# Offsets summed in four row blocks, part of w2's low halves by TensorE, earlier statistics for chunk 2, four copies by GpSimd

### What is the reference?

```python
def _L0_xattn_ref(x, layer_idx, weight):          # per position s one 128x128 matrix
    w = weight[layer_idx]
    return jnp.einsum('bsd,sod->bso', x, w)

def _L0_ffn_ref(x, router_W, router_b, sW1, sb1, sW2, sb2, eW1, eb1, eW2, eb2):
    E, K = 15, 3
    shared = jax.nn.relu(xt @ sW1 + sb1) @ sW2 + sb2
    logits = xt @ router_W + router_b
    probs = jax.nn.softmax(logits, axis=-1)
    top_p, top_i = jax.lax.top_k(probs, K)
    ...                                             # cw[n, e]: top_p where chosen, else 0
    h = jax.nn.relu(jnp.einsum('nd,edh->neh', xt, eW1) + eb1)
    ye = jnp.einsum('neh,ehd->ned', h, eW2) + eb2
    routed = jnp.einsum('ned,ne->nd', ye, cw)
    return (shared + routed).reshape(b, l, d)

x = x + jnp.tanh(g_xattn[0]) * _L0_xattn_ref(_layernorm(x), itok_S_0_31, ctx_1024)   # x: 32 x 128 x 128
x = x + jnp.tanh(g_ffn[0]) * _L0_ffn_ref(_layernorm(x), ...)
```

### What does the change do?

The offsets are now summed with w2 as the moving operand and b1 spread into a 32 column block per expert, into four blocks of 32 rows of one bank, copied out by ScalarE, folded by one matmul with a block matrix, and split by ScalarE and VectorE. W2's low parts 8 to 15 are computed as ident x w2 - ident x w2_hi on TensorE and copied by ScalarE, not subtracted by VectorE. Chunk 2's first statistics run on VectorE beside chunk 0's gates, and its x is loaded ahead of chunk 1's matrices. Matrices 12 to 15 of chunk 1 are copied from SBUF by GpSimd, not by DMA. In the start TensorE's order is changed (transposes of chunk 0 around w1's sums) and four fillers are dropped.

```diff
-    A_2 = dict(stats1=5, means1=6, rsqrt1=7, norm1=8, transpose1=11, copy1=10, cross=12, add=13, stats2=14, rsqrt2=15)
+    A_2 = dict(rsqrt1=3, norm1=7, transpose1=10, copy1=10, cross=12, add=13, stats2=14, rsqrt2=15)
+    PICK_POOL = 12
-    W2_LO_DVE = [(6, 8), (8, 12), (12, 16)]
+    W2_LO_DVE = [(6, 8)]
+    W2_LO_PE = [(8, 12), (12, 16)]
 # SyncE
-            gather(1)
+            load_x(sp, 2)
+            gather(1, range(0, PICK_POOL))
             write_gates(0)
-            load_x(sp, 2)
 # GpSimd
+            def pick(own):
+                pool.wait_ge(ctx_copied_act, CTX_COPIES_ACT)
+                pool.wait_ge(ctx_copied_dve, CTX_COPIES_DVE)
+                for n in own:
+                    pool.tensor_copy(ctx_of_pos[1][:, n, :],
+                                     ctxT[:, bass.ds(at[n - PICK_POOL], 1), :].rearrange("p a o -> p (a o)"))\
+                        .then_inc(picked_pool, 1)
             rsqrt1(0)
+            pool.wait_ge(picked_dve, TILES)
+            pick(range(PICK_POOL, PICK_POOL + 2))
             rsqrt_first(0)
             rsqrt_first(1)
             pool.wait_ge(first_normed, 2)
+            pick(range(PICK_POOL + 2, POS))
             lo_w1(0)
 # TensorE
-            def offsets(es):
 ...
-                for e in es:
-                    mm = nc.tensor.matmul(att_bank[:, e:e + 1], w2_raw[:, e + 1, :],
-                                          b1T[:, e:e + 1], start=False, stop=e == E - 1)
+            def offsets():
 ...
+                nc.tensor.matmul(att_bank[0:BLOCK, 0:D], ident[0:NE, 0:BLOCK], b2rows[:, :], start=True, stop=False)
+                for e in range(E):
+                    q = e % Q
+                    mm = nc.tensor.matmul(att_bank[BLOCK * q:BLOCK * q + BLOCK, 0:D], off_b1[:, e, :],
+                                          w2_raw[:, e + 1, :], start=e in (1, 2, 3), stop=e >= E - Q)
+                mm.then_inc(off_summed, 1)
+            def sum_lo_w2(n):
+                a, b = W2_LO_PE[n]
+                pe.wait_ge(w2_hi_made, 3)
+                pe.wait_ge(off_ready, 1)
+                if n > 0:
+                    pe.wait_ge(w2_lo_act, n)
+                nc.tensor.matmul(att_bank[:, :], ident[:, :], w2_raw[:, a:b, :].rearrange("p e d -> p (e d)"),
+                                 start=True, stop=False)
+                nc.tensor.matmul(att_bank[:, :], neg_ident[:, :], w2_hi[:, a:b, :].rearrange("p e d -> p (e d)"),
+                                 start=False, stop=True).then_inc(w2_lo_summed, 1)
+            def fold_offsets():
+                pe.wait_ge(off_copied, 1)
+                pe.wait_ge(fold_made, 2)
+                nc.tensor.matmul(att_bank[0:3 * BLOCK, 0:D], off_fold[:, :, :].rearrange("p b j -> p (b j)"), off_sum[:, :],
+                                 start=True, stop=True).then_inc(off_folded, 1)
-            sum_lo_w1(0)
+            sum_w1(0)
+            take_w1_hi(0)
 ...
-            keep_awake(2, z[1])
-            sum_lo_w1(1)
-            transpose_first(0)
-            keep_awake(5, z[1])
-            transpose_first(1)
-            keep_awake(3, z[1])
+            keep_awake(4, z[1])
+            transpose_first(0)
+            sum_w1(1)
+            transpose_first(1)
+            take_w1_hi(1)
+            keep_awake(2, z[1])
-                    if c == 0 and 6 <= u <= 9:
-                        offsets(range(4 * (u - 6), min(4 * (u - 5), E)))
+                    if c == 0 and u == 6:
+                        offsets()
+                    if c == 0 and u == 8:
+                        fold_offsets()
+                    if c == 0 and u in (10, 11):
+                        sum_lo_w2(u - 10)
-                    if c == 0 and u == 11:
-                        transpose_offsets()
 # ScalarE
-                    if c == 0 and u == 10:
+                    if c == 0 and u == 6:
                         copy_offsets()
+                    if c == 0 and u == 8:
+                        hi_offsets()
+                    if c == 0 and u in (10, 11):
+                        copy_lo_w2(u - 10)
 # VectorE
+            nc.vector.tensor_copy(off_b1[:, :, :].rearrange("p e j -> p (e j)")[:, 0:E * (BLOCK + 1) - BLOCK:BLOCK + 1],
+                                  BIAS_BANK[:, 0:E]).then_inc(off_b1_made, 1)
             gates(0)
+            stats1(2, range(0, 2))
             copy_parts_first()
+            stats1(2, range(2, 4))
+            means1(2)
             copy_spread(0)
-                    if c == 0 and u == 8:
-                        lo_w2(1)
-                    if c == 0 and u == 12:
-                        lo_w2(2)
-                    if c == 0 and u == 10:
-                        split_offsets()
+                    if c == 0 and u == 9:
+                        lo_offsets()
```

More of the change, by code:

```diff
@@ L128, in gated_moe_block @@
         scales_in, scales = sb("scales_in", [P, 2]), sb("scales", [P, 2])
-        b1rows, b2rows, off_rows = sb("b1rows", [NE, H]), sb("b2rows", [NE, D]), sb("off_rows", [PARTS_ROWS, D], F32R)
+        b1rows, b2rows, off_rows = sb("b1rows", [NE, H]), sb("b2rows", [NE, D]), sb("off_rows", [3 * BLOCK, D], F32R)
         b1T, neg_b1T = sb("b1T", [P, NE]), sb("neg_b1T", [P, NE])
-        off_blocks = sb("off_blocks", [P, 3, BLOCK])
+        off_b1 = sb("off_b1", [P, E, BLOCK])
+        off_sum, off_fold, off_half = sb("off_sum", [P, D]), sb("off_fold", [P, 3, BLOCK]), sb("off_half", [P, 2, BLOCK])
         selector = sb("selector", [PARTS_ROWS, NE], F32R)
@@ L198, in gated_moe_block @@
              "router_split", "scales_ready"))
[L199 to L205, removed]
+        (ctx_transposed, ctx_copied_act, ctx_copied_dve, picked_act, picked_dve, picked_pool, w1_hi_made, w2_hi_made, w1_lo_summed, w1_lo_act,
+         w1_lo_pool, w2_lo_dve, w2_lo_pool, w2_lo_summed, w2_lo_act) = (sem(n) for n in
+            ("ctx_transposed", "ctx_copied_act", "ctx_copied_dve", "picked_act", "picked_dve", "picked_pool", "w1_hi_made", "w2_hi_made",
+             "w1_lo_summed", "w1_lo_act", "w1_lo_pool", "w2_lo_dve", "w2_lo_pool", "w2_lo_summed", "w2_lo_act"))
+        (biases_transposed, biases_copied, fold_made, off_b1_made, off_summed, off_copied, off_folded, off_hi, off_ready) = (
+            sem(n) for n in ("biases_transposed", "biases_copied", "fold_made", "off_b1_made", "off_summed", "off_copied",
+                             "off_folded", "off_hi", "off_ready"))
         ln1_stats, ln1_mean_var, ln1_var_eps, ln1_rstd, ln1_shift, ln1_done, xn_early = (sem(n) for n in
@@ L382, in _ @@
             pool.memset(gates_tok[:, :, :, :], 0.0).then_inc(zeros_set, 1)
-            pool.memset(off_blocks[:, :, :], 0.0).then_inc(zeros_set, 1)
+            pool.memset(off_b1[:, :, :], 0.0).then_inc(zeros_set, 1)
             pool.wait_ge(zeros_set, 1)
@@ L389, in _ @@
             pool.wait_ge(fillers_set, 3)
+            pool.tensor_tensor(off_half[:, :, :], ident[:, 0:2 * BLOCK].rearrange("p (b j) -> p b j", b=2),
+                               ident[:, 2 * BLOCK:P].rearrange("p (b j) -> p b j", b=2), ALU.add).then_inc(fold_made, 1)
+            pool.wait_ge(fold_made, 1)
+            pool.tensor_tensor(off_fold[:, :, :], off_half[:, 0:1, :].to_broadcast([P, 3, BLOCK]),
+                               off_half[:, 1:2, :].to_broadcast([P, 3, BLOCK]), ALU.add).then_inc(fold_made, 1)
             def rsqrt1(c):
@@ L443, in low @@
                                    ALU.subtract).then_inc(t_lo_made_pool, 1)
+            pool.wait_ge(idx_ready, 1)
+            at = nc.values_load_multi_w_load_instructions(
+                idx[0:1, POS + PICK_POOL:2 * POS], engines=(pool.engine,), min_val=0, max_val=NMAT - 1,
+                skip_runtime_bounds_check_because="brought into range on the chip")[1]
+            def pick(own):
[5 more added lines that the diff above has]
+                        .then_inc(picked_pool, 1)
             rsqrt1(0)
+            pool.wait_ge(picked_dve, TILES)
+            pick(range(PICK_POOL, PICK_POOL + 2))
             rsqrt_first(0)
@@ L521, in cross @@
                 if c == 1:
-                    pe.wait_ge(ctx_gathered[1], 16 * POS)
+                    pe.wait_ge(ctx_gathered[1], 16 * PICK_POOL)
+                    pe.wait_ge(picked_pool, POS - PICK_POOL)
                     pe.wait_ge(direct_copied_dve, 1)
                 else:
-                    pe.wait_ge(ctx_gathered[c % 2], 16 * POS * ((c + 1) // 2))
+                    pe.wait_ge(ctx_gathered[c % 2], 16 * (POS * ((c + 1) // 2) - (POS - PICK_POOL) * (c % 2)))
                     pe.wait_ge(x1_ready, c - 1)
                 if c == 2:
-                    pe.wait_ge(off_ready, 1)
+                    pe.wait_ge(w2_lo_act, len(W2_LO_PE))
                 if c > 2:
@@ L603, in first @@
                         pe.wait_ge(biases_copied, 2)
+                        pe.wait_ge(off_b1_made, 1)
                     if u in (a for a, b in W1_LO_POOL):
@@ L639, in second @@
```

(43 more changed lines are left out.)

### What does the profiler show before the change?

One profiled execution on the slowest core, in us unless ns is written; L12 is line 12 of the kernel. 1 busy time (PEld: TensorE's weight loads), 2 busy tenths in 40 slices (PEclk: granted clock), 3 DMA queues, 4 the chain that ended last, 5 costly groups with the idle time before them and its releaser, 6 DMA issues.

```text
span 244.9 us, 4806 instructions
## 1 busy us (share of the span) xinstructions
PE 234.6 (96%) x1343; PEld 187.3 (76%) x1343; DVE 185.7 (76%) x528; ACT 139.8 (57%) x268; POOL 161.1 (66%) x178
## 2 busy tenths in 40 slices
PE   7879999899999999999999999999999999999993
PEld 7737688578878878788778887888878878887881
DVE  3678798987889499977897689967897698745561
ACT  1486857466846873469427762579346645554431
POOL 3223857688985947596748866696459764897740
PEclk9999999999999999999999999999999999999999
DMA  6993497439773699459715952395017801880101
GB/s 191 287 312 109 123 375 224 129 95 351 225 245 88 172 388 313 115 192 385 242 55 181 415 186 63 97 388 212 3 48 289 349 7 49 276 367 0 46 1 43
DMA packets 30684, 46.74 MB, mean 191 GB/s; under 512 B 4393, under 2 KB 23114, under 8 KB 28610
## 3 DMA queue, kind: packets, MB, share of 16 engines
q1 hardware_dynamic: 30080, 46.17, 56.1%
q10 hardware_dynamic: 578, 0.26, 0.5%
HBM read 36.73 MB, written 2.34 MB: 160 GB/s over the span
## 4 chain that ended last, share of the span: by engine, by line
PE 70%; SPq 10%; DVE 7%; issue 4%; ACT 3%; DMA 2%; POOL 2%; DVEq 0%; POOLq 0%; ACTq 0%
PE z L615 9%; PE y_bank L647 9%; PE y_bank L645 9%; PE y_bank L646 9%; PE z L617 9%; PE z L616 9%; SPq L291 8%; PE y_bank L711 2%; PE att_bank L533 2%; DMA gates_all<-gates_scratch 2%; DVE t_all L1197 2%; PE att_bank L591 1%; PE flip_bank L495 1%; PE small_bank L677 1%; PE flip_bank L553 1%
## 5 line engine op out<-in xcount | busy, mean ns | idle before, releaser
L442 POOL TENSOR_TENSOR t_lo<-t_all,t_hi 128x512 fp32r<-128x512 f32 x97 | 127.0, 1320 | 49.0 <-ACT t_hi L911 48.4
L911 ACT ACTIVATE t_hi<-t_all 128x512 fp32r<-128x512 f32 x128 | 79.0, 627 | 73.4 <-DVE t_all L1197 71.9
L1197 DVE SCALAR_TENSOR_TENSOR t_all<-z,neg_b1T,gates_all 128x512 f32<-128x512 f32 x120 | 87.6, 744 | 24.5 <-PE z L617 15.0
L615 PE MATMUL z<-x_hi,w_hi 128*128 128x512 f32 x126 | 53.0, 421 | 0.2 <-ACT t_all L901 0.2
L647 PE MATMUL y_bank<-t_lo,w_hi 128*128 128x512 f32 x128 | 50.6, 395 | 0.0
L645 PE MATMUL y_bank<-t_hi,w_hi 128*128 128x512 f32 x128 | 50.5, 395 | 0.0
L646 PE MATMUL y_bank<-t_hi,w_lo 128*128 128x512 f32 x128 | 50.5, 395 | 0.0
L617 PE MATMUL z<-x_hi,w_lo 128*128 128x512 f32 x126 | 49.8, 395 | 0.0
L616 PE MATMUL z<-x_lo,w_hi 128*128 128x512 f32 x126 | 49.6, 393 | 0.0
L1206 DVE TENSOR_TENSOR t_lo<-t_all,t_hi 128x512 fp32r<-128x512 f32 x31 | 26.7, 861 | 9.1 <-ACT t_hi L911 9.1
L645 PEld LDWEIGHTS y_bank<-t_hi,w_hi 128*128 128x128 f32 x128 | 24.1, 188 | 5.8 <-ACT gates_all L886 0.4
(11 more groups left out here) (165 smaller groups left out, 267.0 us busy)
## 6 DMA issues: line engine op xcount, KB each, us to landing
gates_all<-gates_scratch SPq DMA_DIRECT2D x16, 1024.0 KB, 7.2
ctx_of_pos<-ctxT SPq DMA_DIRECT2D x112, 64.0 KB, 2.4
gates_all<-gates_scratch SPq DMA_DIRECT2D x14, 512.0 KB, 5.0
gates_all<-gates_scratch SPq DMA_DIRECT2D x8, 768.0 KB, 8.6
x_sb<-in_x SPq DMA_DIRECT2D x30, 64.0 KB, 2.1
out_dram<-out_sb SPq DMA_DIRECT2D x28, 64.0 KB, 1.7
gates_all<-in_ctx SPq DMA_DIRECT2D x3, 512.0 KB, 6.3
gates_all<-in_ctx SPq DMA_DIRECT2D x2, 256.0 KB, 7.8
```

Source lines behind the costliest of these rows:

```text
L442: pool.tensor_tensor(t_lo[n][:, :], t[n], t_hi[n][:, :].bitcast(F32), ALU.subtract).then_inc(t_lo_made_pool, 1)
L615: nc.tensor.matmul(zu, w1_hi[:, u, :], x2_hi[p][:, :], start=True, stop=False)
L911: nc.scalar.activation(t_hi[n][:, :], t[n], ACT.Copy).then_inc(t_hi_made, 1)
L1197: nc.vector.scalar_tensor_tensor(t[n], z[u % Z_BANKS][:, :], neg_b1T[:, u:u + 1], gates_all[:, u - 1, :], ALU.max, ALU.mult).then_inc(t_re ...
```

### How fast was the old version?

| | before |
|---|---|
| time, median of 3 (range) | 246.62 us (246.26 to 248.16) |
| profiled execution: time / span | 246.72 us / 244.9 us |
| PE / PEld busy | 234.6 us (96%) / 187.3 us (76%) |
| DVE / ACT / POOL busy | 185.7 us (76%) / 139.8 us (57%) / 161.1 us (66%) |
| granted TensorE clock | 1.00 in each stretch |
| PE busy in 24 to 32, 32 to 40, 40 to 48, 48 to 56 us | 7.42, 7.45, 7.70, 7.40 of 8 us |
| PE busy in 64 to 80, 80 to 120, 120 to 200 us | 16.00 of 16, 39.91 of 40, 79.95 of 80 us |

### What was expected?

TensorE was taken to bound the kernel, gapless from 57 us on. Chunk 0's steps +0.6, VectorE's relief -0.2, the start -0.4 and fewer DMA matrices -0.2 gave -0.2 us: 246.3 us, between 245.0 and 247.6 in 8 cases of 10.

### Did it help?

Run time went up by 0.92%.

The changed kernel takes 250.25 us in the median (247.74 to 252.49, 18 runs) against 247.13 us of the kernel before (246.26 to 248.65, 18 runs). The ratio is 1.0092, with a 95% interval of 1.0065 to 1.0118: slower by 0.9%. Each run also has its mean granted TensorE clock: 0.969 to 0.996 (median 0.982) for the changed kernel, and 0.988 to 1.000 for the kernel before on the chip of the first four experiments. The three slowest of the 18 runs, 252.1 us and up, are left out of the ratio; the two medians of all runs would give 1.0126.

A forecast was written before the change was run, and what follows sets the result against it.

The forecast's parts named there:

- TensorE bounds, and only the start and chunk 0 matter: Whole kernel: TensorE runs without a gap from 57 us on, so only the start and chunk 0's steps move the end.
- The narrow offset matmuls: Chunk 0's steps: 32 narrow instructions save 1.8 us, some 1.2 us ahead of xn's transposes becoming a longer wait.
- w2's sums: Chunk 0, behind xn's transposes: two sums add 2.2 us, filling the 0.60 us gates' wait and perhaps the same again.
- The net of chunk 0's steps: Chunk 0's steps on TensorE, between the start and the steady part: about 0.6 us lost.
- VectorE's relief: Chunk 0's gates: VectorE loses two 0.70 us subtractions and chunk 2's statistics; TensorE waits for it only there; 0.2 us gained.
- The start: Start: second transposes no longer stand behind five fillers, so x_hi, router and gates come some 0.4 us sooner.
- Four fewer matrices by DMA: Chunk 1's matrices: fewer by DMA, GpSimd's copies in idle time; first cross waits for VectorE's copy; 0.2 us gained.
- The sum: Whole kernel: +0.6 - 0.2 - 0.4 - 0.2, that is -0.2 us, giving 246.3 us.
- way to the other side: Chunk 0: w2's sums wait for the new offsets chain and each other through ScalarE; TensorE stands some 1.5 us; 248.2 us.

The follow-up runs named there:

- the first four experiments: Changed kernel with, in turn: chunk 2's rsqrt in step 6 (1.0092); offset sums copied first (1.0057); 30 fillers (1.0046); w2's low parts on VectorE (1.0025).
- four other kernels: Changed kernel with: offset sums copied first (1.0057); chunk 2's rsqrt in step 6 (1.0092); statistics put back (1.0009); statistics and w2's low parts put back (0.9973).

### Why was the prediction wrong?

The forecast was 246.3 us (245.0 to 247.6), a change of -0.2 us and nothing beyond 1%. Measured were 250.25 us against 247.13 us, a ratio of 1.0092 (1.0065 to 1.0118): it lies within 1%, but outside the range and on the slower side. Of the miss of 3.9 us, 0.5 us lie in the start value, the 246.62 us of three runs. The main cause is that two parts of the change made chunk 0's steps longer, the sums of w2's low parts on TensorE and the earlier statistics of chunk 2:

- With both parts put back the ratio was 0.9973 (0.9940 to 1.0006), 1.2% or 2.9 us under the changed kernel, so that nothing of the loss against the kernel before was left. With w2's low parts alone put back it was 0.67% lower, with the statistics alone 0.83%.
- How they cost it is read from the traces. The two sums take 2.3 us of TensorE where it has no slack. The statistics part goes with a stop of TensorE ahead of chunk 1's xn, 3.35 us in the changed kernel and 2.24 us without that part. With the three stops of 3.35, 3.42 and 3.53 us that were traced the clock fell to half for 7 to 10 us; behind those of 1.70 to 2.25 us, in the traces of four other kernels, it stayed full. Other runs of these four had mean clocks down to 0.969, so a shorter stop did not always keep it. Which piece of the statistics part makes the time is open: GpSimd's order alone changed nothing, and the place of chunk 2's x and the place of the statistics on VectorE were only put back together with it.
- The loss is probably larger than the ratio shows, since a side effect works against it. The new offset buffers move all later SBUF buffers by 2688 bytes, and the matmuls of 512 columns then start 0.2285 us apart and not 0.2323. The same shift alone, by an unused buffer in the kernel before, gave 0.9933. Against that placement the change's own work would cost 1.0092 / 0.9933 = 1.016, or 1.6%. The changed kernel with its buffers placed as before measured 1.0123 (1.0057 to 1.0189): that fits 1.6%, but does not exclude 0.9%. Its pace was 0.2323 us again, so the pace is shown and its price in time only roughly.
- The rest, 0.4% (0.9973 against 0.9933), is left with the new offsets, GpSimd's copies and the new start, together; they were not separated, and the two intervals overlap, so it may be nothing.

Point by point:

- **TensorE bounds, and only the start and chunk 0 matter.** Half right. The losses lie there: TensorE was 4.5 us late when it added chunk 0's offsets to y (57.59 against 53.09 us). But 1.4 us came back in the steady part, which the forecast held to be untouched. Nothing in the rows of before told it.
- **The narrow offset matmuls save 1.8 us, mostly ahead of the transposes that wait for xn, where it turns into a wait.** Right in kind: the sums took 1 us, and TensorE arrived at 36.8 us and not 38.5, 1.7 us earlier and not 1.2. The wait was undersized. The prediction stretched 0.55 us by 1.2, to 1.75; it was 3.35 us. This is the step that failed first. It took xn's time as given, while the same change moved chunk 2's rsqrt ahead of chunk 1's on GpSimd, so that xn's shift ended at 37.69 us and not 36.66, and put ScalarE's copy and the fold, 0.3 us on TensorE, between xn and its transposes. These began 1.4 us later than before, where the forecast had them unmoved. Putting GpSimd's order back alone shortened the stop but did not lower the measured time (1.0092 again), so this delay by itself is not the loss.
- **The clock.** Not in the sum at all, without a reason given. After the stop the granted clock was 0.50 from about 41.2 to 48 us. With 30 fillers (small matmuls that nothing waits for) in the stop it stayed at 1.00, and the way from the fold to the gates took 11.37 us and not 13.10, so it cost 1.7 us net there. In time the fillers gave 0.46%, which is not clear of noise, and they ran 1.1 us beyond the stop. In the 18 runs the 3 with a mean clock of 0.995 and above took 247.74 to 248.19 us, the 11 at 0.983 and below 249.50 to 252.49 us.
- **w2's sums cost 2.2 us of TensorE, half of it hidden in the gates' wait.** The price was right: without them that way is 2.3 us shorter (10.78 against 13.10 us). The hiding failed: the stop and the slow clock had already made TensorE later than the gates (ready at 49.86 us, while TensorE came to them at 53.20), so nothing was waited for and nothing was hidden. The net of chunk 0's steps was set at +0.6 us; 4.3 us came, and 0.2 us more from ahead of them.
- **VectorE's relief gives 0.2 us.** No gain is seen. VectorE stood idle for 1.85 and 2.27 us around 52 and 55 us, waiting for TensorE: it was relieved of work that cost nothing there.
- **The start gains 0.4 us.** Half right: the router began at 19.85 and not 20.15 us, the gates' transposes at 25.09 and not 25.35. But the 0.3 us did not reach the steps, as chunk 1's `cross` waited for its matrices and began at 28.45 and not 28.28 us.
- **Four fewer matrices by DMA give 0.2 us.** The gain did not come. GpSimd's four copies took 0.29 us each in idle time, as thought, but x of chunk 2 was put in front of the other twelve, which began 3.5 us later; `cross` of chunk 1 waited 0.67 us for them, and up to 2.23 us in kernels with one other thing changed. The prediction looked at the number of issues and not at what was put ahead of them.
- **The sum** of the four terms is -0.2 us as stated; from 246.62 us that is 246.4 and not 246.3, and with the 1.5 us of the way to the other side it is 247.9 and not 248.2.
- **The way to the other side** named the new chain of offsets with a stop of 1.5 us at w2's sums. The chain was the place, but the wait came one link earlier, at the fold, behind xn in ScalarE's program. The one at the sums appeared (0.7 to 1.1 us) only in executions that kept the full clock there.

### What carries over to other kernels?

When work is taken from the busiest engine, follow it to the next thing it waits for, and see that the same change doesn't make that thing later: here the 1.7 us saved ran into xn, which the change itself had made 1.03 us later on GpSimd, and the idle stretch was followed by half clock. Work given to TensorE in a stretch where it is nearly full (two sums, 2.3 us) costs its full price, even where other engines are relieved: put back on VectorE, they gave 1.7 us. And before judging a change of under 1%, time the old kernel with only its buffers moved as the new one moves them: an unused buffer alone was worth 0.7% here.

### What did the runs show of the hardware?

- **The pace of matmuls depends on where the buffers lie in SBUF.** Ten kernels fall into two groups: 0.2321 to 0.2330 us per matmul of 512 columns in both with the old placement, 0.2273 to 0.2302 us in all eight with buffers moved by 2688 bytes, each as the mean of a stretch of 20 us between 60 and 240 us, at the same granted clock of 1.00. The kernel with only the unused buffer isolates it. Which buffer does it, and which property of the address, wasn't tried. The Trainium skill, page "TensorE: Matmul & The Clock Gate", section "Wait — 56ns, not 53.3ns?", has 215.7 ns from start to start for 512 columns at full clock; both placements here lie above that, by some 13 and 17 ns.
- **A faster TensorE meets new waits.** With the buffer, the pace alone would be worth 2.9 us, and 1.6 us were measured, part of which may be a higher mean clock.
- **One stop of 3.35 us led to about 7 us at half clock**, which cost 1.7 us net, as it covered a wait of 1.09 us further on. With stops of 3.42 and 3.53 us in the same place the clock fell as well; behind stops of 1.70, 1.75, 2.24 and 2.25 us the clock stayed at 1.00. Over its runs the changed kernel scattered by 4.75 us with mean clocks of 0.969 to 0.996; with fillers in the stop, by 2.8 us with 0.988 to 1.000.
